# Layer 0 of a four-layer graph attention kernel: every fourth block of weights in three rounded passes, half the ring, and another order of the opening

## The chip, the core and the metric

The kernel runs on one core of a Trainium2 chip. The metric is the device time of one execution in microseconds, as the median of several runs. The engines are TensorE (PE, with its weight loads shown as PEld), VectorE (DVE), ScalarE (ACT), GpSimd (POOL) and SyncE (SP, which issues transfers).

## What is computed

Four graph attention layers act on x (8192 nodes by 128 features) with one adjacency matrix adj (8192 by 8192, int32). Layer 0 has no weight matrix; layers 1 to 3 multiply by a 128 by 128 matrix first. Cut to layer 0 and what surrounds it:

```python
h1 = h @ a[:d]; h2 = h @ a[d:]
e = leaky_relu(h1 + h2.T, negative_slope=0.01)
attention = softmax(where(adj > 0, e, NEG_BIG), axis=1)
return attention @ h
...
x = _layernorm(x + _L0_gnn_ref(x, adj, L0_gnn_a), axis=-1)
```

A row without any neighbour gets the mean of all rows.

## The kernel before

The nodes are cut into 64 blocks of 128. Sixteen superblocks of four blocks (512 nodes, four "tiles") are the outer loop of each layer, written out for the first and last and as a hardware loop between them; on PE and DVE the loop of layer 0 has two superblocks in its body. Inside a superblock the 64 blocks of neighbours are taken in four parts (`PARTS`) of eight chunks (`CHUNKS`) of two blocks.

In layer 0 the weights of a block of 128 neighbours against the 512 nodes are made by one DVE instruction (line 1015): the larger of a row value and a column value, times the 0/1 mask. The rows `w_rows` lie in SBUF, the mask too; in layers 2 and 3 the rows are read from PSUM. Two blocks make a `pair`, in a ring of `RING` = 8. PE multiplies each pair's tiles (line 785): a tile's 128 by 128 weights are loaded as the stationary operand, and `y` (the block's features times a column factor, with the factor itself as the 129th column) moves through it in f32. PE runs such a multiplication as two instructions with a weight load each. `pair_made` and `pair_free` count pairs both ways.

The mask of layer 0 is made on the way. SP loads adj in pieces of 128 by 2048 int32 (`load_piece`, line 292), four pieces for a part. DVE turns pieces 0 and 1 of a part to bytes (`compare_piece`, line 886) and ACT pieces 2 and 3 (`squash_piece`, line 460). PE transposes them (`turn_piece`, line 679) after the first four chunks of the part before, ACT copies the result out of PSUM (`keep_piece`, line 470), and SP saves the part to HBM for layers 1 to 3 (line 312). DVE starts a part only when its four pieces are kept.

Per superblock ACT also makes the diagonals from which PE spreads the next superblock's row values (`make_diag`, `spread_w`, `keep_w`), and the tail of the superblock before (division, residual, layer norm) runs in stages on DVE in part 1, with two small steps on POOL (`norm`), the scaling on ACT (`normalise`, line 580) and a running sum of the new rows on POOL (`add_new`, line 366, a 128x512 addition). POOL does little else in layer 0. In layers 2 and 3 it makes the low half of split weights (`low_weights`, line 377), a subtraction of the same shape.

The opening of layer 0 (`between(0)`) loads x, sums it on PE in four quarters (line 707, x as stationary operand and one column of ones moving), scores all rows on DVE (line 894), spreads the maximum (line 729), makes the exponents on ACT, and turns the first four mask pieces, all compared on DVE.

In layers 1 to 3 PE already uses operands rounded to fp32r ("rounded" here): the features are stationary there and 512 columns of weights move. Layer 1 takes both halves of the features (line 829), layers 2 and 3 three products for every second block (lines 842, 843 and 845).

Of the kernel before, what the change touches and what calls it, by code (L numbers as in the profile page):

```python
# [6 lines left out]
P = 128  # L7
# [6 lines left out]
RING = 8  # L14
QB = 4
# [10 lines left out]
VC = D + 1  # L26
DL = D - 1
# [21 lines left out]
def gat4(nc, x, adj, a0, w1, b1, a1, w2, b2, a2, w3, a3, out):  # L49
# [8 lines left out]
    with ExitStack() as ctx:  # L58
# [55 lines left out]
        with ExitStack() as stack:  # L114
            pair = sb("pair", [P, RING, 2, W], F32, stack)
            w_rows = sb("w_rows", [P, 2, W], F32, stack)
            y = sb("y", [P, NB, VC], F32, stack)
# [44 lines left out]
        piece_first = sem("piece_first")  # L162
        piece_squashed = sem("piece_squashed")
# [38 lines left out]
        y0_more = sem("y0_more")  # L202
        y_made = sem("y_made")
# [34 lines left out]
        T_SPREAD = ps[:, 5, 2 * P:3 * P]  # L238
# [30 lines left out]

        def split_count(l, s, c):  # L270

            return ((l - 2) * S + s) * NC + c
# [7 lines left out]
        def _(sp):  # L280
            def load_piece(s, m, t):
                g = s * PARTS + m
                if not (isinstance(g, int) and g == 0):

                    if t >= COMPARED:
                        if isinstance(g, int) and g == 1:
                            sp.wait_ge(piece_first, t - COMPARED + 1)
                        else:
                            sp.wait_ge(piece_squashed, (g - 2) * SQUASHED + t - COMPARED + 1)
                    else:  # L290
                        sp.wait_ge(piece_compared, (g - 1) * COMPARED + t + 1)
# [46 lines left out]
        def _(pool):  # L338
# [29 lines left out]
            def zero_sums(l):  # L368

                pool.wait_ge(x_summed, l + 1)  # L370
# [9 lines left out]
            def low_values(l, q):  # L380
# [21 lines left out]
            for l in range(LAYERS):  # L402
# [9 lines left out]
                if l == 0:  # L412
                    low_w(1, slice(TILES, 2 * TILES))
                    with pool.Fori(0, S - 2) as s:
                        low_w(s + 2, bass.ds(TILES * (s + 2), TILES))
                        norm(l, s)
                        add_new(l, s)
                    for s in (S - 2, S - 1):
                        norm(l, s)
                        add_new(l, s)  # L420
# [13 lines left out]
        def _(act):  # L434
# [18 lines left out]
            def squash_piece(s, m, t):  # L453
# [3 lines left out]
                if not (isinstance(g, int) and g == 0):  # L457
# [3 lines left out]
                    .then_inc(piece_squashed, 1)  # L461
# [28 lines left out]
            def make_diag(l, s):  # L490
# [17 lines left out]

                act.wait_ge(w_low_made, s + 1 if l == 0 else S + l - 1)
# [4 lines left out]
                last.then_inc(diag_made, 1)  # L514

# [9 lines left out]
            def between(l):  # L525
                if l:

                    act.wait_ge(x_kept, 16 * (l * S + 1))
                act.wait_ge(exponents_made, l + 1)
# [11 lines left out]
                if l == 0:  # L541
                    nc.scalar.activation(y[:, :, D], vcol[:, :], ACT.Copy).then_inc(y0_made, 1)
                if l == 0:
                    keep_w(l, 0)
                if l == 0:
                    act.wait_ge(half_made, 1)
                    for t in range(TILES):
                        keep_piece(0, 0, t)
                if l == 0:
                    act.wait_ge(mean_summed, 1)  # L550
                    nc.scalar.activation(mean[:, :], mean_sums(0), ACT.Copy).then_inc(mean_kept, 1)
# [38 lines left out]
            def values0(m):  # L590

                for k in range(PB * m, PB * (m + 1)):
                    done = nc.scalar.activation(y[:, k, 0:D], X[:, k, :], ACT.Identity, scale=vcol[:, k:k + 1])
                done.then_inc(y0_more, 1)

            def superblock0(s, first, last):

                for m in range(PARTS):
                    if first and m + 1 < PARTS:
                        values0(m + 1)  # L600
                    if m + 1 < PARTS or not last:
                        for t in range(TILES):
                            keep_piece(s if m + 1 < PARTS else s + 1, (m + 1) % PARTS, t)
                    if m + 2 < PARTS or not last:
                        for t in range(COMPARED, TILES):
# [543 lines left out]
```

## Time and profile before

| | us |
|---|---|
| median of three runs | 3347.16 |
| lowest and highest run | 3340.61, 3347.32 |
| the profiled execution, its time | 3347.44 |
| its span from first to last instruction | 3345.7 |
| PE busy, whole span | 3233.3 (97%) |
| DVE busy | 3080.6 (92%) |
| ACT busy | 1506.3 (45%) |
| POOL busy | 1637.5 (49%) |

Busy time is the union of an engine's instructions over the span. It does not say which engine sets the pace of a stage; for that the chain of waits and the windows of one stage are read. Layer 0 lies between some 49 and 1120 us.

### The profile page before, as it was taken

How to read it: one execution, taken by the hardware profiler on the slowest of the kernel's cores; microseconds unless marked ns; L12 is line 12 of the kernel's file. 1: busy time of each engine (PE TensorE's matmuls, PEld its weight loads, DVE VectorE, ACT ScalarE, POOL GpSimd, SP SyncE). 2: the span in 40 equal slices, each digit the busy share in tenths (PEclk: the TensorE clock that was granted, in tenths of full speed). 3: DMA queues.
4: the chain of work that ended last, by engine and by line, in shares of the span. 5: the costliest groups of instructions: out<-in, count | busy, mean ns of one | idle time of the engine just before them, and what ended most of it. 6: DMA issues, size and time to landing. Idle time of an engine off the chain costs nothing.

```text
span 3345.7 us, 57759 instructions
## 1 busy us (share of the span) xinstructions
PE 3233.3 (97%) x17085; PEld 2486.9 (74%) x17085; DVE 3080.6 (92%) x6612; ACT 1506.3 (45%) x2476; POOL 1637.5 (49%) x1276
## 2 busy tenths in 40 slices
PE   8999999999999799999899999999979999999998
PEld 8999999999999688888566555565545666666665
DVE  7888888898889799999899999999989999999998
ACT  4655565565555400000354444444436444444443
POOL 0100010011001322222488888888869887888886
PEclk9999999999999899999899999999989999999999
DMA  8887788887878243444222222222212222222220
GB/s 308 322 331 307 305 336 315 313 328 309 329 301 319 105 153 140 158 147 147 95 79 94 79 82 81 93 82 91 82 70 76 94 81 80 94 92 78 94 81 32
DMA packets 87502, 560.90 MB, mean 168 GB/s; under 512 B 10384, under 2 KB 11536, under 8 KB 21776
## 3 DMA queue, kind: packets, MB, share of 16 engines
q1 hardware_dynamic: 75840, 541.10, 42.8%
q10 hardware_dynamic: 11472, 17.44, 1.4%
q8 instruction: 98, 1.61, 0.2%
q14 instruction: 92, 0.75, 0.1%
HBM read 474.62 MB, written 71.30 MB: 163 GB/s over the span
## 4 chain that ended last, share of the span: by engine, by line
PE 72%; DVE 12%; issue 9%; POOL 6%; ACT 1%; DVEq 0%; DMA 0%; POOLq 0%; ACTq 0%
PE ps L785 28%; PE ps L835 14%; PE ps L829 14%; DVE split L1015 6%; POOL split_lo L377 5%; PE ps L845 4%; PE ps L843 4%; PE ps L842 4%; PE ps L679 3%; DVE full L1015 2%; PE ps L811 1%; DVE Z L894 1%; ACT Xnew L580 1%; PE ps L721 0%; DVE Z L1051 0%
## 5 line engine op out<-in xcount | busy, mean ns | idle before, releaser
L377 POOL TENSOR_TENSOR split_lo<-split,split_hi 128x512 fp32r<-128x512 f32 x1024 | 1297.4, 1296 | 284.8 <-ACT split_hi L628 280.3
L835 PE MATMUL ps<-full,y_full 128*128 128x512 f32 x2048 | 1048.4, 593 | 3.0 <-DVE full L1015 3.0
L785 PE MATMUL ps<-y,pair 128*128 128x129 f32 x8192 | 969.0, 276 | 3.2 <-DVE pair L1015 3.2
L628 ACT ACTIVATE split_hi<-split 128x512 fp32r<-128x512 f32 x1024 | 620.1, 628 | 739.6 <-DVE split L1015 717.6
L785 PEld LDWEIGHTS ps<-y,pair 128*128 128x128 f32 x8192 | 945.8, 193 | 5.4 <-DVE pair L1015 3.7
L842 PE MATMUL ps<-split_hi,y_split_r 128*128 128x512 f32 x1024 | 813.4, 794 | 0.0
L1015 DVE SCALAR_TENSOR_TENSOR full<-ps,ccol,mask 128x512 f32<-128x512 f32 x1024 | 761.1, 743 | 24.6 <-PE ps L835 2.9
L1015 DVE SCALAR_TENSOR_TENSOR split<-ps,ccol,mask 128x512 f32<-128x512 f32 x1024 | 759.1, 741 | 0.0
L1015 DVE SCALAR_TENSOR_TENSOR pair<-w_rows,ccol,mask 128x512 f32<-128x512 f32 x1024 | 705.0, 749 | 6.1 <-ACT mask L470 0.8
L829 PE MATMUL ps<-bits_r,y_r 128*128 128x512 f32 x2048 | 472.4, 391 | 9.6 <-POOL y_r L385 5.8
L829 PEld LDWEIGHTS ps<-bits_r,y_r 128*128 128x128 f32 x2048 | 384.5, 189 | 91.5 <-POOL y_r L385 10.5
L835 PEld LDWEIGHTS ps<-full,y_full 128*128 128x128 f32 x2048 | 383.8, 189 | 88.7 <-DVE y_full L989 4.4
L357 POOL TENSOR_TENSOR w_low<-wcol,w_high (+2 forms) x18 | 11.0, 613 | 883.8 <-ACT w_high L500 873.4
L470 ACT ACTIVATE mask<-ps 128x1024 uint16<-128x1024 uint16 x256 | 258.4, 1023 | 400.1 <-PE ps L679 356.7
L845 PE MATMUL ps<-split_lo,y_split_r 128*128 128x512 f32 x1024 | 412.2, 403 | 10.1 <-POOL split_lo L377 9.7
L843 PE MATMUL ps<-split_hi,y_split_r 128*128 128x512 f32 x1024 | 406.3, 397 | 0.0
L1012 DVE CAST bits_r<-mask 128x512 fp32r<-128x512 uint8 x1024 | 373.9, 436 | 10.8 <-PE ps L829 3.4
L842 PEld LDWEIGHTS ps<-split_hi,y_split_r 128*128 128x128 f32 x1024 | 194.0, 189 | 251.4 <-issue 184.9
L843 PEld LDWEIGHTS ps<-split_hi,y_split_r 128*128 128x128 f32 x1024 | 194.8, 190 | 242.8 <-issue 242.6
L350 POOL TENSOR_TENSOR rstd<-spread,power 128x4 f32<-128x4 f32 x64 | 76.7, 1198 | 425.2 <-DVE minus L1077 425.2
L886 DVE TENSOR_SCALAR bytes_in<-adj_in 128x2048 uint8<-128x2048 int32 x130 | 158.9, 1225 | 133.0 <-ACT mask L470 128.6
L845 PEld LDWEIGHTS ps<-split_lo,y_split_r 128*128 128x128 f32 x1024 | 192.3, 188 | 84.4 <-POOL split_lo L377 41.5
(115 smaller groups left out, 2056.5 us busy)
## 6 DMA issues: line engine op xcount, KB each, us to landing
adj_in<-in_adj_dram SPq DMA_DIRECT2D x256, 1024.0 KB, 7.3
mask<-mask_scratch SPq DMA_DIRECT2D x192, 1024.0 KB, 4.8
mask_scratch<-mask SPq DMA_DIRECT2D x64, 1024.0 KB, 4.2
X<-Xnew ACTq DMA_DIRECT2D x48, 256.0 KB, 4.1
X<-in_x_dram SPq DMA_DIRECT2D x4, 1024.0 KB, 11.8
out_dram<-Xnew ACTq DMA_DIRECT2D x16, 256.0 KB, 2.0
arows<-in_L_gnn_a_dram ACTq DMA_DIRECT2D x1, 128.0 KB, 6.3
W<-in_L_gnn_W_fc_dram ACTq DMA_DIRECT2D x1, 64.0 KB, 9.7
```

The lines of the kernel that those rows point to most:

```text
L377: nc.gpsimd.tensor_tensor(split_lo[:, c % RING, :], split[:, c % RING, :], split_hi[:, c % RING, :].bitcast(F32), ALU.subtract).then_inc(l ...
L470: nc.scalar.activation(halves[:, m, t, :], ps[:, 4 + t, :].bitcast(U16), ACT.Copy)\
L628: nc.scalar.activation(split_hi[:, c % RING, :], split[:, c % RING, :], ACT.Copy)\
L785: mm = pe.matmul(sums0(slot)[:, t, 0:VC], pair[:, c % RING, b, t * P:(t + 1) * P], y[:, PB * m + 2 * c + b, :], start=False, stop=end and ...
L829: mm = pe.matmul(to, y1_r[:, 2 * c + b, part, :], bits_r[:, c % RING, b, :], start=opens and b + part == 0, stop=ends and b + part == 2, s ...
L835: pe.matmul(to, y_full[:, c, :], full[:, c % RING, :], start=opens, stop=False, skip_group_check=True).then_inc(full_free, 1)
L842: pe.matmul(to, y_split_r[:, c, 0, :], high, start=False, stop=False, skip_group_check=True)
L843: pe.matmul(to, y_split_r[:, c, 1, :], high, start=False, stop=False, skip_group_check=True)
L845: pe.matmul(to, y_split_r[:, c, 0, :], low, start=False, stop=ends, skip_group_check=True).then_inc(split_free, 1)
L886: nc.vector.tensor_scalar(bytes_in[:, t, :], adj_in[:, t, :], 0.0, None, ALU.is_gt)\
L1012: done = nc.vector.tensor_copy(weights, bits)
L1015: done = nc.vector.scalar_tensor_tensor(weights, rows.rearrange("p (t i) -> p t i", t=TILES), ccol[:, bass.ds(PB * m + c * 2 + b, 1)], bit ...
```

## The change

In layer 0 the second block of every odd chunk, one block in four, is now split. ACT copies its weights to `high0` (rounded), POOL subtracts that from the weights to make `low0` (rounded), and PE multiplies three times for each tile: high weights by high y, high weights by low y, low weights by high y. `y` is divided accordingly: `y0` keeps three blocks of four in f32, and `y0_r` holds a rounded high and low half of the fourth, 130 columns wide (`VP`). DVE makes the low halves of y once, in the first superblock. The ring of pairs has 4 places (`RING0`) instead of 8, and `high0` and `low0` have 2 each. On ACT the new copies stand between the mask copies and squashes, and the diagonals of the next superblock are made in part 0, not 1. On POOL the steps `low_w`, `norm` and `add_new` stand behind subtractions.

In the opening the mean of x is summed on PE directly as rows (ones as stationary operand, 128 columns of x moving), before everything else and without the step on DVE; ACT squashes pieces 0 and 1 of the first part before the exponents, and DVE compares only pieces 2 and 3.

The core of the diff:

```diff
+RING0 = 4
+SLOTS0 = 2
+VP = D + 2
...
-            pair = sb("pair", [P, RING, 2, W], F32, stack)
+            pair = sb("pair", [P, RING0, 2, W], F32, stack)
+            high0 = sb("high0", [P, SLOTS0, W], F32R, stack)
+            low0 = sb("low0", [P, SLOTS0, W], F32R, stack)
...
+        def is_split0(c, b):
+            return b == 1 and c % 2 == 1
...
+            def low_weights0(s, m, j):
+                n = m * QUADS + j
+                pool.wait_ge(high0_made, split0_count(s, n + 1))
+                nc.gpsimd.tensor_tensor(low0[:, n % SLOTS0, :], pair[:, (2 * j + 1) % RING0, 1, :],
+                                        high0[:, n % SLOTS0, :].bitcast(F32), ALU.subtract).then_inc(low0_made, 1)
+
+            def superblock0(s, first, last):
+                for m in range(PARTS):
+                    for j in range(QUADS):
+                        low_weights0(s, m, j)
+                        if m == 0 and j == QUADS - 1 and not last:
+                            low_w(s + 1, bass.ds(TILES * (s + 1), TILES))
+                        if m == 1 and j == QUADS - 1 and not first:
+                            norm(0, s - 1)
+                        if m == 2 and j == 1 and not first:
+                            add_new(0, s - 1)
...
+            def high_weights0(s, m, c):
+                n = split0(m, c)
+                act.wait_ge(pair_made, s * NC + CHUNKS * m + c + 1)
+                nc.scalar.activation(high0[:, n % SLOTS0, :], pair[:, c % RING0, 1, :], ACT.Copy)\
+                    .then_inc(high0_made, 1)
...
+                    for t in range(TILES):
+                        if t in (1, 3):
+                            high_weights0(s, m, t + 2)
+                        if not end or not last:
+                            keep_piece(s if not end else s + 1, (m + 1) % PARTS, t)
+                        if first and not end:
+                            values0(m + 1, t)
+                    for t in range(COMPARED, TILES):
+                        if t == TILES - 1:
+                            high_weights0(s, m, CHUNKS - 1)
+                        if m + 2 < PARTS or not last:
+                            squash_piece(s if m + 2 < PARTS else s + 1, (m + 2) % PARTS, t)
+                    if m == 0 and not last:
+                        high_diag(0, s + 1)
+                    if not end or not last:
+                        high_weights0(s if not end else s + 1, (m + 1) % PARTS, 1)
+                    if m == 0 and not last:
+                        low_diag(0, s + 1)
...
-                    last = pe.matmul(X_SUM, X[:, b, :], ones[:, 0:1], start=b == 0, stop=b == NB - 1)
+                    last = pe.matmul(mean_sums(0), ones[:, :], X[:, b, :], start=b == 0, stop=b == NB - 1)
...
-                    sum_input(0)
-                    sum_input(1)
+                    for k in range(4):
+                        sum_input(k)
+                    for t in range(COMPARED):
+                        turn_piece(0, 0, t)
                     spread_tparts(0)
-                    sum_input(2)
+                    for t in range(COMPARED, TILES):
+                        turn_piece(0, 0, t)
                     spread_w(0, 0)
-                    sum_input(3)
-                    for t in range(TILES):
-                        turn_piece(0, 0, t)
...
-                            for t in range(TILES):
-                                mm = pe.matmul(sums0(slot)[:, t, 0:VC], pair[:, c % RING, b, t * P:(t + 1) * P],
-                                               y[:, PB * m + 2 * c + b, :], start=False,
-                                               stop=end and c == CHUNKS - 1 and b == 1, skip_group_check=True)
+                            if is_split0(c, b):
...
+                                pe.wait_ge(high0_made, split0_count(s, n + 1))
+                                for t in range(TILES):
+                                    for part in range(2):
+                                        pe.matmul(sums0(slot)[:, t, 0:VP], high[:, t * P:(t + 1) * P],
+                                                  y0_r[:, n, part, :], start=False, stop=False, skip_group_check=True)
+                                pe.wait_ge(low0_made, split0_count(s, n + 1))
+                                for t in range(TILES):
+                                    mm = pe.matmul(sums0(slot)[:, t, 0:VP], low[:, t * P:(t + 1) * P],
+                                                   y0_r[:, n, 0, :], start=False, stop=closes, skip_group_check=True)
```

## Rows read from the trace of the kernel before

**Rows 1.** Busy time by windows, layer 0: us, engine busy (x instructions), then means.

```profile
sum 600.00, PE 586.24 PEld 584.44 DVE 519.29 ACT 350.39 POOL 72.56; mean PE 195.41 PEld 194.81 DVE 173.10 ACT 116.80 POOL 24.19
```

**Rows 2.** The chain that ended last, 300 to 400: start us, us, what.

```profile
by line: PE ps L785 84.7%; PE ps L679 10.5%; issue 3.1%; PE ps L721 0.9%; PE ps L773 0.8%
...
365.70 1.79 PE ps L785 x16
...
367.49 0.44 PE ps L679 x4
...
381.75 3.14 issue
```

**Rows 3.** Groups by line, PE, 300 to 900: xcount | busy us, mean ns.

```profile
L785 PE MATMUL ps<-y,pair 128*128 128x129 f32 x4599 | 542.9, 276 | 0.0
```

**Rows 4.** Groups by line, whole span: a rounded stream and weight loads.

```profile
L829 PE MATMUL ps<-bits_r,y_r 128*128 128x512 f32 x2048 | 472.4, 391 | 9.6 <-POOL y_r L385 5.8 <-DVE bits_r L1012 3.8
...
L829 PEld LDWEIGHTS ps<-bits_r,y_r 128*128 128x128 f32 x2048 | 384.5, 189 | 91.5 <-POOL y_r L385 10.5 <-DVE bits_r L1012 1.9
...
L773 PEld LDWEIGHTS ps<-zeros 128*128 128x128 bf16 x32 | 2.8, 103 | 21.4 <-issue 21.2
```

**Rows 5.** Timeline, weight loads: start us, us from first start to last end.

```profile
8.82 13.73 PEld L707 LDWEIGHTS ps<-ones,X 128*128 128x128 f32 x64 [8.82 <-issue]
...
434.53 0.30 PEld L721 LDWEIGHTS ps<-w_diag,ones_r 128*128 128x128 f32 x2
```

**Rows 6.** Groups by line, POOL: whole span, then 1680 to 2500 (layer 2).

```profile
L377 POOL TENSOR_TENSOR split_lo<-split,split_hi 128x512 fp32r<-128x512 f32 x1024 | 1297.4, 1296 | 284.8 <-ACT split_hi L628 280.3
...
L366 POOL TENSOR_TENSOR xsums<-xsums,Xnew 128x512 f32<-128x512 f32 x16 | 21.3, 1334 | 1.8 <-ACT Xnew L580 1.8
```

**Rows 7.** Timeline, layer 0, POOL and DVE around one sum of new rows.

```profile
422.82 5.77 POOL L366 TENSOR_TENSOR xsums<-xsums,Xnew 128x512 f32<-128x512 f32 x1 [1.93 <-ACT Xnew L580]
...
421.41 6.05 DVE L1015 SCALAR_TENSOR_TENSOR pair<-w_rows,ccol,mask 128x512 f32<-128x512 f32 x9
...
428.96 1.23 DVE L886 TENSOR_SCALAR bytes_in<-adj_in 128x2048 uint8<-128x2048 int32 x1 [1.50 <-ACT mask L470]
```

**Rows 8.** Timeline, DVE and POOL where POOL's sum came first.

```profile
1313.05 1.38 DVE L894 SCALAR_TENSOR_TENSOR Z<-Xnew,arows 128x128 f32<-128x128 f32 x1
...
1315.24 0.28 DVE L894 SCALAR_TENSOR_TENSOR Z<-Xnew,arows 128x128 f32<-128x128 f32 x1
...
1085.20 4.41 DVE L1015 SCALAR_TENSOR_TENSOR pair<-w_rows,ccol,mask 128x512 f32<-128x512 f32 x5
...
1085.73 1.34 POOL L366 TENSOR_TENSOR xsums<-xsums,Xnew 128x512 f32<-128x512 f32 x1 [5.97 <-ACT Xnew L580]
```

**Rows 9.** Timeline, DVE: first instruction of each part, superblock from 445 us.

```profile
445.44 1.23 DVE L886 TENSOR_SCALAR bytes_in<-adj_in 128x2048 uint8<-128x2048 int32 x1 [2.67 <-ACT mask L470]
...
461.71 1.23 DVE L886 TENSOR_SCALAR bytes_in<-adj_in 128x2048 uint8<-128x2048 int32 x1 [2.09 <-ACT mask L470]
...
479.35 1.22 DVE L886 TENSOR_SCALAR bytes_in<-adj_in 128x2048 uint8<-128x2048 int32 x1
...
493.81 1.23 DVE L886 TENSOR_SCALAR bytes_in<-adj_in 128x2048 uint8<-128x2048 int32 x1 [1.51 <-ACT mask L470]
...
510.34 1.23 DVE L886 TENSOR_SCALAR bytes_in<-adj_in 128x2048 uint8<-128x2048 int32 x1 [2.71 <-ACT mask L470]
```

**Rows 10.** Who waited for whom, 300 to 900: us, times, longest.

```profile
DVE bytes_in L886 <- ACT mask L470: 74.1, 27, 7.9
```

**Rows 11.** Groups by line, ACT, whole span: the copy to rounded weights.

```profile
L628 ACT ACTIVATE split_hi<-split 128x512 fp32r<-128x512 f32 x1024 | 620.1, 628 | 739.6 <-DVE split L1015 717.6 <-PE ps L845 22.1
```

**Rows 12.** Timeline, the opening: first weights on PE, ACT's table load and squashes.

```profile
49.02 1.29 PE L785 MATMUL ps<-y,pair 128*128 128x129 f32 x8 [3.25 <-DVE pair L1015]
...
46.41 1.28 ACT L460 ACT_TABLE_LOAD   x1
...
47.71 3.90 ACT L460 ACTIVATE bytes_in<-adj_in,half 128x2048 uint8<-128x2048 int32 x2
```

More of the change, by code:

```diff
@@ L237, in gat4, with tparts @@
         X_SUM = ps[:, 3, 0:1]
-        T_SPREAD = ps[:, 5, 2 * P:3 * P]
+        def tparts(l):
+            return ps[:, 5 if l else 7, 2 * P:3 * P]
         def mean_bank(l):
@@ L412, in _ @@
                 if l == 0:
[L413 to L420, printed above, removed]
+                    superblock0(0, True, False)
+                    with pool.Fori(1, S - 1) as s:
+                        superblock0(s, False, False)
+                    superblock0(S - 1, False, True)
+                    norm(l, S - 1)
+                    add_new(l, S - 1)
                 elif l == 1:
@@ L456, in squash_piece @@
                 act.wait_ge(adj_loaded[t], 16 * (g + 1))
-                if not (isinstance(g, int) and g == 0):
+                early = isinstance(g, int) and g == 0
+                if not early:
                     act.wait_ge(piece_turned, TILES * (g - 1) + t + 1)
                 nc.scalar.activation(bytes_in[:, t, :], adj_in[:, t, :], ACT.Sigmoid, bias=half[:, :], scale=STEEP)\
-                    .then_inc(piece_squashed, 1)
+                    .then_inc(piece_early if early else piece_squashed, 1)
             def keep_piece(s, m, t):
@@ L528, in between @@
                     act.wait_ge(x_kept, 16 * (l * S + 1))
+                else:
+                    act.wait_ge(half_made, 1)
+                    for t in range(COMPARED):
+                        squash_piece(0, 0, t)
+                    for t in range(COMPARED):
+                        keep_piece(0, 0, t)
                 act.wait_ge(exponents_made, l + 1)
@@ L588, in normalise, with high_value0 @@
                         .then_inc(x_kept, 16)
[L590 to L594, printed above, removed]
+            def high_value0(m, j):
+                k = PB * m + QB * j + QB - 1
+                return nc.scalar.activation(y0_r[:, m * QUADS + j, 0, 0:D], X[:, k, :], ACT.Identity,
+                                            scale=vcol[:, k:k + 1])
@@ new lines, in values0 @@
+            def values0(m, j):
+                for b in range(QB - 1):
+                    k = PB * m + QB * j + b
+                    nc.scalar.activation(y0[:, full0(m, QB * j + b), 0:D], X[:, k, :], ACT.Identity,
+                                         scale=vcol[:, k:k + 1])
+                high_value0(m, j).then_inc(y0_more, 1)
+            def high_weights0(s, m, c):
[3 more added lines that the diff above has]
+                    .then_inc(high0_made, 1)
@@ L596, in superblock0 @@
             def superblock0(s, first, last):
+                if first:
+                    high_weights0(s, 0, 1)
                 for m in range(PARTS):
-                    if first and m + 1 < PARTS:
-                        values0(m + 1)
-                    if m + 1 < PARTS or not last:
-                        for t in range(TILES):
-                            keep_piece(s if m + 1 < PARTS else s + 1, (m + 1) % PARTS, t)
-                    if m + 2 < PARTS or not last:
-                        for t in range(COMPARED, TILES):
-                            squash_piece(s if m + 2 < PARTS else s + 1, (m + 2) % PARTS, t)
@@ L607, in superblock0 @@
-                    if m == 1 and not last:
-                        make_diag(0, s + 1)
+                    end = m == PARTS - 1
+                    for t in range(TILES):
[5 more added lines that the diff above has]
+                            values0(m + 1, t)
@@ L609, in superblock0 @@
+                    if m == 0 and not last:
+                        low_diag(0, s + 1)
+                    if m == 1 and not first:
+                        normalise(0, s - 1)
                     if m == 2 and not last:
                         keep_w(0, s + 1)
-                    if m == 1 and not first:
-                        normalise(0, s - 1)
             def tail(l, s):
@@ L1094, in superblock @@
                             compare_piece(s if m + 1 < PARTS else s + 1, (m + 1) % PARTS, c)
-                        step(l, s, slot, m, c, c % RING)
+                        step(l, s, slot, m, c, c % (RING if l else RING0))
+                        if l == 0 and first and m == 0 and c == 1:
+                            low_values0(0)
+                        if l == 0 and first and m + 1 < PARTS and c == CHUNKS - 1:
+                            low_values0(m + 1)
                         if l == 0 and first and CHUNKS * m + c in (8, 14, 20, 26):
```

126 lines of the change are left out of this document (89 added, 37 removed).

## The prediction

> **What bounds the kernel now.** I read the busy table by windows first, then the chain that ended last, then one superblock of layer 0 engine by engine. In the 600 us from 300 to 900 TensorE is busy 586, VectorE 519, ScalarE 350, GpSimd 73 [rows 1]. The chain of that stretch is TensorE alone: 84.7% the multiplication of line 785, 10.5% the transposes, 3.1% a gap that nothing in the profile ends [rows 2]. So layer 0 goes at TensorE's pace, and VectorE is next. 4599 multiply instructions of line 785 lie in those 600 us [rows 3] and a superblock has 512, so its period is 600 / (4599 / 512) = 66.8 us. Its four parts are each eight chunks of 1.79 us and four groups of transposes of 0.44 us [rows 2], 16.05 us; 4 x 16.05 is 64.2, and the rest is one spread of w, the opening of the sums and the gap at the loop's end (3.14 us at every second superblock, [rows 2]). The bound outside layer 0 is left alone.
>
> The profiled execution took 3347.44 us with a span of 3345.70; it stands 0.3 us above the median of the runs, so the sum is made on 3347.4. A difference below 0.2% (7 us) could not be told from no change.
>
> **TensorE: 16 blocks of each 64 in three passes.** A full block is 8 instructions (two for each of four tiles), 1.79 / 2 = 0.894 us, or 0.112 each. A split block is 12: four tiles times high x high, high x low, low x high, each with its own weight load. The trace has no rounded multiplication with 130 moving columns, so its pace is bounded. By columns alone it is 472.4 / 2048 = 0.231 us for 512 columns [rows 4], x 130 / 512 = 59 ns. By weight loads it is more: a rounded load shows 189 ns, a bf16 load 103 [rows 4], so the rounded one holds the array 86 ns longer; and two rounded loads of the same weights in a row end 0.30 us after the first began [rows 5], which leaves 0.30 - 0.19 = 0.11 us between their starts. Same weights were loaded twice there, so the double use of the high half saves no load. The sum of x, which moves one column only, is a stream bound by loads: 13.73 us for 64, 0.2145 us each [rows 5], twice 0.107, as half the clock would give; the profile records no clock so early, so that is a reading and not a row. I take 0.110, between 0.107 and the 0.112 of today's blocks, because the loads are nearest in kind. A split block is then 1.32 us, 0.426 more, and a part 16.05 + 4 x 0.426 = 17.75 us. Ends: 0.71 us (59 ns) and 1.39 us (0.116, a load and a little).
>
> The Trainium skill's page TensorE: Matmul & The Clock Gate, section Back-to-back issue gap, gives about 81 ns for a load and multiplication with 128 columns in a stream. The trace's 0.11 between rounded loads speaks against it. By it the split block would be 0.97 us and TensorE's share of the change +20 us instead of +109.
>
> **GpSimd and VectorE: 256 subtractions on a shared way to memory.** This is the term that I expect to decide. The low half is made by GpSimd, 128x512, the same shape as its subtraction in layers 2 and 3, where one takes 1.30 us, and as its sum of new rows, which takes 1.33 there [rows 6]. But in layer 0 that same sum took 5.77 us [rows 7]: it began at 422.82 while VectorE ran weights back to back, and ended at 428.58, 1.1 us after VectorE's last weight instruction ended at 427.46; VectorE's next began only at 428.96. The weights of layer 0 read both their rows and the mask from SBUF; those of layers 2 and 3 read the rows from PSUM. When GpSimd does get in, VectorE pays: two equal score instructions take 0.28 us, and 1.38 when GpSimd's sum lies over it [rows 8]; five weight instructions take 4.41 us with GpSimd's 1.34 in them [rows 8], where nine without take 6.05, 0.67 each [rows 7], which is 3.4 for five. So in layer 0 the two exclude each other, and each new subtraction costs VectorE 1.0 to 1.1 us. I take 1.1.
>
> On who goes first, the row shows VectorE going on for 4.6 us, some six instructions, after GpSimd had asked. The Trainium skill's page SBUF — State Buffer, section SBUF: two separate sides, has whichever of the two starts first hold the shared pair for its whole instruction. The trace agrees on exclusion, but not that the wait is one instruction. By the page the starved case below could not happen, and I give it less for that.
>
> VectorE's work in the superblock from 445.44 to 510.34, idle time before a part taken out [rows 9]: part 0 is 461.71 - 2.09 - 445.44 = 14.2 us, part 1 17.6 (the tail of the superblock before is in it), part 2 493.81 - 1.51 - 479.35 = 13.0, part 3 13.8. Four subtractions add 4.4 to each, and in part 2 the sum of new rows adds 1.1. In part 1 some of VectorE's work reads PSUM or has one operand, and dependent steps leave gaps; the part has 17.6 - 13.0 = 4.6 us more than part 2, and I let two subtractions hide in that at the most: 19.8 to 22.0, taken as 20.9. The parts become 18.6, 20.9, 18.5 and 18.2 us. All four exceed TensorE's 17.75. Sum 76.2, against 4 x 16.05 = 64.2 now; of the 66.8 - 64.2 = 2.6 us beside the parts I keep 2.2, since part 3 covers the spread of w: 78.4 against 66.8, or +11.6 us, x 16 = **+186 us**. The ends: if the subtractions cost VectorE nothing, 4 x 4 x 0.426 x 16 = +109; if each costs 1.3 and none hides in part 1, 19.4 + 22.8 + 19.5 + 19.0 = 80.7, or +258.
>
> **What else moves.** ScalarE gets 256 copies of 0.63 us [rows 11], 10 us in a superblock where it has 66.8 x 350 / 600 = 39 now: covered. In order, the copy for chunk 7 stands behind a squash of 1.95 us [rows 12], and in part 0 the copy for the next part behind a table load of 1.28 and the first half of w's diagonals; by the chunk times above TensorE needs these 2 to 4 us later, so I price it at nothing; without that cover 2 us a superblock, 32 in all. Norm, w's low part and the sum of new rows wait in GpSimd's queue behind subtractions; their readers are a part away: nothing. The ring of 4 pairs still holds 4 x 2 = 8 us of TensorE's work, and VectorE's lead is set today by the mask pieces (74.1 us of its waits in the 600, [rows 10]): nothing by itself. SP's loads wait on the same compares as now.
>
> **The opening.** TensorE's first multiplication of weights began at 49.02 us [rows 12]. Before it the sum of x was cut in two, its last half behind the scores, then all 16 transposes, and ScalarE's four mask copies. Now the sum runs first, two pieces are squashed and turned while the scores are still made, and x's mean needs no step on VectorE. If its pace doubles while 128 columns move (it stayed at 0.2145 while one moved), I reach the first multiplication some 10 us earlier; then chunk 1 needs a copy that stands behind the table load and two squashes (1.28 + 3.90 us, [rows 12]), and part of it goes back. If the pace stays the 128 instructions take 128 x 0.2145 = 27.5 us from 8.8, the spread maximum comes 10 us later, and nothing is won. I take -8; ends -10 and +3.
>
> Sum: 3347.4 + 186 - 8 = 3525 us.
>
> **Rivals.** (1) The subtractions find VectorE idle often enough to cost nothing, and only the weight loads count: 3347.4 + 109 - 8 = 3448. For it: in part 2 and 3 VectorE has room; against: the 5.77 us and the 1.38 us. Chance 0.18. (2) GpSimd is starved each time as its sum is today: 17 x 5.77 = 98.1 us a superblock with its sum, 31.3 more, +501, 3840. Against it: the ring of 4 soon fills, VectorE then stops and lets GpSimd in. 0.10. (3) A rounded pass with few columns runs at four times the column price, 0.23 us: 12 x 0.23 - 0.894 = 1.87, x 256 = +478, 3817. The rows with 512 columns show one pass. 0.03. (4) Faster: rounded loads hide behind the passes as bf16 loads do, so a split block is 12 x 0.059 = 0.71 us, 0.186 less, -48 in all, and the subtractions run in VectorE's pauses: 3347.4 - 48 - 8 = 3291. It decides below 0.0745 us an instruction (0.894 / 12), and only if both hold, since with VectorE's 1.1 us the parts stay at 18 and above. 0.06. (5) The pace falls right at that point: 3340, no change. 0.02. (6) The pace is 0.081 us and the subtractions are hidden: 3359, slower. 0.03. The Trainium skill's page on TensorE named above has that pace.
>
> **The numbers.** The forecast has 0.58, its own range 3450 to 3600. With rival 1 it holds 0.76; a range from 3430 to 3640 takes both and the near ends of the costs. Slower: 0.58 + 0.18 + 0.10 + 0.03 + 0.03 = 0.92; the same 0.02; faster 0.06.
>
> **What would show it.** Right: weight loads of rounded blocks 0.107 to 0.112 apart; GpSimd's new subtraction far over 1.3 us on the mean; weight instructions of VectorE with single ones near 1.8 us; TensorE waiting for the low half, and its busy share in layer 0 falling under 97%; the first multiplication near 39 us. Wrong in the main step: the subtraction at 1.3 us with VectorE's weights still 0.67 us apart. Wrong in the bound: TensorE with no waits and instructions 59 ns apart. Layers 1 to 3 should keep their lengths.

## The result and the profile after

The changed kernel takes 3510.33 us (median of 4 runs, 3508.07 to 3512.81), the kernel before 3344.15 in the runs beside them; the ratio is 1.0497 [1.0479, 1.0516]. That is 166 us slower, 15 us short of the forecast of 3525 and inside its range.

The busy table by windows, 300 to 900 us of the kernel after, answers [rows 1]:

```profile
sum 600.00, PE 573.28 PEld 567.92 DVE 568.91 ACT 369.86 POOL 232.42; mean PE 191.09 PEld 189.31 DVE 189.64 ACT 123.29 POOL 77.47
```

TensorE has fallen from 586 us to 573 (95.5%), VectorE has risen from 519 to 569 and GpSimd from 73 to 232. Two engines are now nearly full at once. The groups by line of the same stretch (count | busy, mean ns | idle before):

```profile
L1142 DVE SCALAR_TENSOR_TENSOR pair<-w_rows,ccol,mask 128x512 f32<-128x512 f32 x497 | 455.3, 967 | 24.3 <-PE ps L889 17.3 <-PE ps L893 4.1
L893 PE MATMUL ps<-y,pair 128*128 128x129 f32 x2974 | 374.9, 280 | 0.4
...
L426 POOL TENSOR_TENSOR low<-pair,high 128x512 fp32r<-128x512 f32 x124 | 201.8, 1628 | 347.2 <-ACT high L671 347.0
...
L889 PE MATMUL ps<-y_r,low 128*128 128x130 f32 x496 | 77.1, 278 | 14.9 <-POOL low L426 14.9
```

VectorE's weights in the same stretch of the kernel before:

```profile
L1015 DVE SCALAR_TENSOR_TENSOR pair<-w_rows,ccol,mask 128x512 f32<-128x512 f32 x575 | 395.8, 749 | 3.3
```

A superblock has 384 full-precision instructions of line 893 left, so its period is 600 / (2974 / 384) = 77.5 us; it was 66.8 by [rows 3], and 78.4 was forecast. Sixteen times 10.7 is 171 us: the loss lies in layer 0. The rest kept its length: from VectorE's first `bits_r` of layer 1 to the end it is 2215 us in both (3345.7 - 1130.5 and 3511.0 - 1296.1). VectorE makes the same 1024 pieces of weights in layer 0, but one takes 967 ns where it took 749 (4 x 0.218 = 0.87 us for each subtraction, since there are four pieces to one). The subtraction itself takes 1.63 us on the mean.

The timeline around the longest wait of a superblock, GpSimd first, then VectorE, then TensorE (start us, us from first start to last end):

```profile
461.10 1.27 POOL L426 TENSOR_TENSOR low<-pair,high 128x512 fp32r<-128x512 f32 x1 [3.86 <-ACT high L671]
466.21 1.72 POOL L426 TENSOR_TENSOR low<-pair,high 128x512 fp32r<-128x512 f32 x1 [3.83 <-ACT high L671]
470.96 2.90 POOL L426 TENSOR_TENSOR low<-pair,high 128x512 fp32r<-128x512 f32 x1 [3.02 <-ACT high L671]
```

```profile
458.95 1.42 DVE L1142 SCALAR_TENSOR_TENSOR pair<-w_rows,ccol,mask 128x512 f32<-128x512 f32 x2
...
461.27 2.32 DVE L1142 SCALAR_TENSOR_TENSOR pair<-w_rows,ccol,mask 128x512 f32<-128x512 f32 x2
...
464.06 5.08 DVE L1142 SCALAR_TENSOR_TENSOR pair<-w_rows,ccol,mask 128x512 f32<-128x512 f32 x6
469.07 1.22 DVE L994 TENSOR_SCALAR bytes_in<-adj_in 128x2048 uint8<-128x2048 int32 x1
470.20 1.41 DVE L1142 SCALAR_TENSOR_TENSOR pair<-w_rows,ccol,mask 128x512 f32<-128x512 f32 x2
471.53 1.22 DVE L994 TENSOR_SCALAR bytes_in<-adj_in 128x2048 uint8<-128x2048 int32 x1
472.66 3.07 DVE L1142 SCALAR_TENSOR_TENSOR pair<-w_rows,ccol,mask 128x512 f32<-128x512 f32 x3
```

```profile
454.52 2.00 PE L893 MATMUL ps<-y,pair 128*128 128x129 f32 x16
...
462.47 1.09 PE L885 MATMUL ps<-y_r,high 128*128 128x130 f32 x8
463.40 0.61 PE L889 MATMUL ps<-y_r,low 128*128 128x130 f32 x4
463.85 0.62 PE L770 MATMUL ps<-ident,bytes_in 128*128 128x128 f32 x4
...
471.13 1.09 PE L885 MATMUL ps<-y_r,high 128*128 128x130 f32 x8
473.92 0.66 PE L889 MATMUL ps<-y_r,low 128*128 128x130 f32 x4 [1.69 <-POOL low L426]
474.42 3.55 PE L893 MATMUL ps<-y,pair 128*128 128x129 f32 x16
```

Read three things there. Two weight instructions alone take 1.42 us; with the subtraction of 461.10 over them they take 2.32, and six take 5.08 with that of 466.21. At 470.96 it is GpSimd that is kept out: it ends at 473.86, 1.26 us (what an undisturbed one takes) after 472.60, so it got in as the compare of 471.53 ended. TensorE waits 1.69 us for that half. And the split block goes from 462.47 to 463.85: 1.38 us for 12 instructions, 0.115 each.

Behind that wait the same 16 multiplications take 3.55 us instead of 2.00. The windows say why (columns: stretch, its us, busy of the five engines, PEclk, DMA share, GB/s):

```profile
470.00:474.60 4.60, 2.91 (x27) 2.77 (x26) 4.60 (x6) 2.77 (x3) 3.64 (x2) 1.00 0.84 297
474.60:478.00 3.40, 3.40 (x18) 3.40 (x18) 3.40 (x5) 2.28 (x5) 2.83 (x3) 0.50 1.01 424
478.00:482.00 4.00, 4.00 (x38) 4.00 (x37) 3.34 (x5) 2.36 (x3) 1.71 (x2) 1.00 1.00 414
```

The granted clock stands at 0.50, 1.2 GHz, after the wait, and is back at 1.00 by 478. So TensorE's 95.5% holds slow work too. The half clock does not follow every time: behind the same wait of 1.70 us at 318.96 the clock stays at 1.00 and the 16 multiplications, from 319.46, take 2.00 us. Of 14 such waits between 150 and 1200 us, 10 have the half clock behind them.

The chain that ended last, 300 to 440:

```profile
by line: PE ps L893 37.5%; issue 21.7%; PE ps L885 11.1%; POOL low L426 10.6%; PE ps L770 6.7%; PE ps L889 6.7%; ACT bytes_in L507 2.5%; ACT L545 0.9%; PE ps L812 0.7%; PE ps L865 0.6%; ACT high L671 0.4%; POOL w_low L386 0.4%; POOLq L425 0
```

No line of VectorE's stands among these. From 319.6 to 365.6 us, in parts 2, 3 and 0, the chain is TensorE's without a wait; then it passes over ScalarE and, through part 1, from one subtraction of GpSimd's to the next. The 3 to 4 us between two of them stand there as "issue"; by GpSimd's timeline it waits in them for ScalarE's copies. So not every part has the same limit.

The opening, TensorE's timeline (answers [rows 12]):

```profile
8.85 16.90 PE L798 MATMUL ps<-X,ones 128*128 128x128 f32 x128 [8.85 <-DMA X<-in_x_dram]
25.58 0.60 PE L770 MATMUL ps<-ident,bytes_in 128*128 128x128 f32 x4
...
39.02 3.81 PE L893 MATMUL ps<-y,pair 128*128 128x129 f32 x16 [1.79 <-DVE pair L1142]
```

The first weights are multiplied at 39.02 us, 10.0 earlier than before.

### The profile page after: what moved, and what is told of

Its sections match the earlier page's. It is cut to its first block, busy times and chain, and to the rows that moved or that the text cites. A ratio compares the mean times of both kernels' runs of the same rounds, so it can differ in the third digit from the quotient of the medians.

```text
span 3511.0 us, 60859 instructions
## 1 busy us (share of the span) xinstructions
PE 3365.2 (96%) x18107; PEld 2611.9 (74%) x18107; DVE 3322.3 (95%) x6625; ACT 1654.3 (47%) x2740; POOL 2000.4 (57%) x1532
## 4 chain that ended last, share of the span: by engine, by line
PE 60%; issue 14%; DVE 11%; POOL 10%; ACT 4%; DMA 0%; DVEq 0%; POOLq 0%; SPq 0%; ACTq 0%
PE ps L943 13%; PE ps L893 13%; PE ps L937 13%; POOL split_lo L407 6%; DVE split L1142 5%; PE ps L885 4%; PE ps L953 4%; PE ps L951 4%; PE ps L950 4%; POOL low L426 3%; PE ps L770 2%; PE ps L889 2%; DVE full L1142 2%; ACT bytes_in L507 1%; PE ps L919 1%
## 5 line engine op out<-in xcount | busy, mean ns | idle before, releaser
L1142 DVE SCALAR_TENSOR_TENSOR pair<-w_rows,ccol,mask 128x512 f32<-128x512 f32 x1024 | 922.4, 952 | 59.8 <-PE ps L889 43.2
L426 POOL TENSOR_TENSOR low<-pair,high 128x512 fp32r<-128x512 f32 x256 | 418.6, 1635 | 733.6 <-ACT high L671 733.3
L893 PE MATMUL ps<-y,pair 128*128 128x129 f32 x6144 | 781.3, 282 | 4.4 <-DVE pair L1142 4.0
L893 PEld LDWEIGHTS ps<-y,pair 128*128 128x128 f32 x6144 | 744.3, 198 | 8.3 <-DVE pair L1142 6.6
L885 PE MATMUL ps<-y_r,high 128*128 128x130 f32 x2048 | 280.7, 280 | 1.6 <-issue 1.6
L671 ACT ACTIVATE high<-pair 128x512 fp32r<-128x512 f32 x256 | 159.9, 625 | 231.0 <-DVE pair L1142 230.3
```

The costliest lines, as they stand in the source:

```text
L426: nc.gpsimd.tensor_tensor(low0[:, n % SLOTS0, :], pair[:, (2 * j + 1) % RING0, 1, :], high0[:, n % SLOTS0, :].bitcast(F32), ALU.subtract). ...
L885: pe.matmul(sums0(slot)[:, t, 0:VP], high[:, t * P:(t + 1) * P], y0_r[:, n, part, :], start=False, stop=False, skip_group_check=True)
L893: mm = pe.matmul(sums0(slot)[:, t, 0:VC], pair[:, c % RING0, b, t * P:(t + 1) * P], y0[:, full0(m, 2 * c + b), :], start=False, stop=False ...
L1142: done = nc.vector.scalar_tensor_tensor(weights, rows.rearrange("p (t i) -> p t i", t=TILES), ccol[:, bass.ds(PB * m + c * 2 + b, 1)], bit ...
```

## The experiments

Theory A is the forecast's: VectorE and GpSimd exclude each other, and together they pace layer 0. Theory B, called S in the last three, is its rival: TensorE's own loads pace it, and the subtraction counts only where TensorE is seen to wait. Each edit is against the changed kernel unless it says otherwise.

**Two passes of three.**

```diff
-                                    for part in range(2):
+                                    for part in range(1):
```

> The changed kernel without the product of high weights and low y: a split block has 8 instructions instead of 12, everything else (copies, subtractions, waits) stays. Theory A, as forecast: VectorE and GpSimd together set the pace of a part (18.2 to 20.9 us), so the time stays near 3510, within 15 us. Theory B: TensorE's weight loads set it, and each of 16 x 16 x 4 instructions left out gives back 0.112 us: 115 us less, 3395, or down to the next bound, some 3395 to 3430.

3496.59 us, 1.045 [1.0434, 1.0466]. A third of the loads of each split block is gone, and only 14 us with it. The groups by line, 300 to 900, then the same stretch by windows, then the chain that ended last from 300 to 440:

```profile
L1142 DVE SCALAR_TENSOR_TENSOR pair<-w_rows,ccol,mask 128x512 f32<-128x512 f32 x504 | 480.1, 1006 | 13.3 <-PE ps L889 6.7 <-PE ps L893 3.7
L893 PE MATMUL ps<-y,pair 128*128 128x129 f32 x2990 | 376.9, 280 | 6.6 <-DVE pair L1142 4.5
```

```profile
sum 600.00, PE 530.79 PEld 514.80 DVE 584.01 ACT 370.30 POOL 233.92; mean PE 176.93 PEld 171.60 DVE 194.67 ACT 123.43 POOL 77.97
```

```profile
by line: DVE pair L1142 44.2%; issue 27.3%; PE ps L893 10.7%; DVE bytes_in L994 5.0%; PE ps L770 2.2%; PE ps L889 1.6%; DVE Z L1178 1.5%; PE ps L885 1.4%; DVE stats L1195 1.1%; DVE G L1170 0.8%; DVEq L1124 0.7%; DVE Z L1002 0.7%; DVE G L101
```

Over half of the chain is VectorE's now and a sixth TensorE's (27.3% is "issue", time that the profile puts to no wait), and VectorE is busy 97%. The period is 600 / (2990 / 384) = 77.1 us: what VectorE and GpSimd need with TensorE relieved. A subtraction costs VectorE 4 x (1006 - 749) = 1.03 us, inside the forecast's 1.0 to 1.1.

**No subtraction.**

```diff
-                pool.wait_ge(high0_made, split0_count(s, n + 1))
-                nc.gpsimd.tensor_tensor(low0[...], pair[...], high0[...], ALU.subtract)...
+                return
...
-                                high, low = high0[:, n % SLOTS0, :], low0[:, n % SLOTS0, :]
+                                high = low = high0[:, n % SLOTS0, :]
```

> The changed kernel without GpSimd's 256 subtractions: the third pass takes the high weights again, so the part of the result from the low weights is wrong in value and TensorE has the same 12 instructions. Theory A: TensorE's own pace is left, 4 x 17.9 + 2.2 = 73.8 us a superblock against 78.4, about 74 us less, 3436. Theory B: only the one stall of 2.0 us a superblock and the half clock behind it (3.4 us at half pace, 1.7 us) go, 16 x 3.7 = 59 less, 3451, with TensorE's waits at the low half gone and its share near 99%.

3452.78 us, 1.0318 [1.0302, 1.0335]; 57.6 us are the subtractions' beside all twelve instructions, and the other 109 us of the loss are there without any subtraction. The windows and TensorE's line of 300 to 900:

```profile
sum 600.00, PE 587.11 PEld 585.31 DVE 481.03 ACT 386.05 POOL 31.51; mean PE 195.70 PEld 195.10 DVE 160.34 ACT 128.68 POOL 10.50
```

```profile
L890 PE MATMUL ps<-y,pair 128*128 128x129 f32 x3102 | 385.7, 278 | 0.0
```

TensorE is full again and VectorE has a fifth of its time free. The time is B's 3451 and not A's 3436, but A took its 74 us from the forecast period of 78.4. Its 73.8 for TensorE alone came out at 600 / (3102 / 384) = 74.3, and from the measured 77.5 the difference is 16 x 3.7 = 59 us, 3451 by A too. So this run does not tell the two apart; the run before says that B's loads are not what holds the changed kernel.

**Both at once, and half a subtraction.** Two passes without the subtraction; and two passes with a subtraction of 256 columns in place of 512, where the last pass of tiles 2 and 3 takes the high weights. Both leave out part of the result.

> The changed kernel with 8 instructions for a split block and without GpSimd's subtractions (the product of high weights and low y and the low weights are left out); ScalarE's copies, their order and the ring of 4 stay. If the 3497 of the run with two passes is the pace of VectorE and GpSimd, it falls to TensorE's of before with the new opening, 3338 to 3348. Rival: the copies on ScalarE, which TensorE waits for in order, or the ring hold the pace; then it stays above 3450.

3346.95 us, 1.001 [1.0, 1.0019].

> The changed kernel with two passes (as e1) and subtractions of 256 instead of 512 columns, so that half of the low weights is left out too. If VectorE is held for as long as GpSimd works, each costs 0.55 us instead of 1.1, the parts become 16.4, 19, 16.3 and 16.5 and the superblock some 70.4 us, 110 us less than 3497: 3370 to 3400. If the cost is one of handing over, by the instruction, it stays within 30 us of 3497.

3384.37 us, 1.0116 [1.0099, 1.0133]. So the four corners are 3347 with neither, 3453 with the third pass alone (+106), 3497 with the subtraction alone (+150) and 3510 with both (+163). Two costs that added up would give 3603; the larger one hides nearly all of the other. Half the length of GpSimd's work costs 37 of the 150 us, inside the 3370 to 3400 expected if VectorE is held for as long as GpSimd works, and far from a price by the instruction.

**The subtraction on VectorE.**

```diff
+            def low_weights0(s, n):
+                c = 2 * (n % QUADS) + 1
+                dve.wait_ge(high0_made, split0_count(s, n + 1))
+                nc.vector.tensor_tensor(low0[:, n % SLOTS0, :], pair[:, c % RING0, 1, :],
+                                        high0[:, n % SLOTS0, :].bitcast(F32), ALU.subtract).then_inc(low0_made, 1)
```

It is called a chunk later, behind the weights of the next; GpSimd's is gone.

> The changed kernel, complete, but VectorE makes the low weights itself, each one chunk later, and GpSimd's subtractions are gone. A 128x512 f32 subtraction should cost VectorE 0.67 to 0.7 us as its weights do, less than the 1.1 it loses to GpSimd's: parts of 17.9 (TensorE), 20.4, 17.9 and 18.4, between the 3453 of the run without subtractions and 3495. Rival: VectorE now waits in order for ScalarE's copies, which stand behind squashes, and the time is 3510 or more.

3456.27 us, 1.0334 [1.0317, 1.0352]. VectorE makes all the low halves besides its own work, and the kernel is 54 us faster than with two engines on it. Timeline of VectorE and the chain from 300 to 440:

```profile
452.93 0.68 DVE L1123 TENSOR_TENSOR low<-pair,high 128x512 fp32r<-128x512 f32 x1
```

```profile
by line: PE ps L891 58.4%; PE ps L883 18.2%; PE ps L768 9.9%; PE ps L887 9.6%; issue 2.7%; PE ps L810 0.7%; PE ps L863 0.6%
```

One takes 0.68 us there; on GpSimd it cost VectorE 0.87 (in the changed kernel) to 1.03 (with two passes) without VectorE doing any of it. The chain is TensorE's but for 2.7%. So it is the exclusion, not the subtraction's work, that makes 54 of the 57 us between 3453 and 3510.

**64 columns instead of 130.**

```diff
-                                        pe.matmul(sums0(slot)[:, t, 0:VP], high[:, t * P:(t + 1) * P],
-                                                  y0_r[:, n, part, :], ...
+                                        pe.matmul(sums0(slot)[:, t, 0:VP // 2 - 1], high[:, t * P:(t + 1) * P],
+                                                  y0_r[:, n, part, 0:VP // 2 - 1], ...
```

> The changed kernel with 64 instead of 130 columns moving in the rounded passes (the other columns of the split blocks' products are left out). If the weight load sets the spacing of 0.112 us, the time stays within 5 us of 3510 and the spacing stays 0.107 to 0.112. If a rounded pass of few columns runs slower by the column (130 columns in 0.108 us would be two cycles each), the spacing halves and 3072 x 0.053 = 163 us could go, down to the next bound, 3350 to 3420.

3512.67 us, 1.0495 [1.0478, 1.0512]. The time alone could not tell, as VectorE's pace covers a gain of TensorE; its timeline can:

```profile
472.18 0.63 PE L889 MATMUL ps<-y_r,low 128*128 128x64 f32 x4
472.64 2.92 PE L893 MATMUL ps<-y,pair 128*128 128x129 f32 x24
```

(472.64 - 472.18) / 4 = 0.115 us with 64 columns, (463.85 - 463.40) / 4 = 0.113 with 130 in the changed kernel: the columns do not set the pace, and the load is what is left.

**The opening alone.** No block split, the ring of 8 kept; ScalarE's order and the place of the diagonals are the changed kernel's.

> All of the change but the split and the halved ring: the new opening, ScalarE's new order and diagonals in part 0, every block in f32, ring of 8. By the forecast's term 8 us less than the kernel before (ends 10 less, 3 more), 3336. By the trace of the changed kernel the first opening of the sums comes at 36.6 us instead of 45.1, 8.5 us earlier; rival: the first superblock gives it back, and it is level.

3337.72 us, 0.9968 [0.9957, 0.9979] (8 runs): 8.4 us faster than the kernel before beside it, and the fastest version of this study. From 300 to 900 it makes 4602 multiplications where the kernel before made 4599, so the gain is the opening's.

**The ring alone.** The kernel before with 4 places.

> The kernel before with a ring of 4 pairs in layer 0 and nothing else changed. As forecast: nothing, since VectorE's lead is set by the mask pieces; level within 7 us. Rival: the shorter lead shows as waits of TensorE in part 1, where VectorE has 17.6 us of work against 16.05, 1 to 2 us a superblock, 16 to 32 us slower.

3356.69 us, 1.0036 [1.0022, 1.0051]: 12 us slower, where the forecast had nothing.

**Is it the one late subtraction?** Theory S reads the 57 us off the timeline above: one wait in each superblock, and the half clock behind it. Three runs go at it. In the first VectorE makes just that one low half, in the second another one that nobody waited for:

```diff
+                        if (m, j) != (1, QUADS - 1):
+                            low_weights0(s, m, j)
...
+                        if l == 0 and m == 2 and c == 0:
+                            low_weights0(s, 2 * QUADS - 1)
```

> VectorE makes one of the sixteen low halves of a superblock, the one that took GpSimd 2.90 us at 470.96 and before which TensorE waited (the last of part 1); GpSimd makes the other fifteen. Theory A (VectorE and GpSimd, excluding each other, pace every part of layer 0): only a sixteenth of the exclusion goes, 57 / 16 = 4 us, so about 3507. Theory S (TensorE's loads pace layer 0 as in the run without subtraction, 3453, and what lies above them is this one stall per superblock and the slower clock behind it): the stall goes and the time falls to 3453 to 3470, TensorE's waits for the low half from 14.9 us in the 600 to under 5. Between: the stall moves to a neighbour, 3480 to 3500.

> The control of the run that moves the blocked subtraction: VectorE makes one other low half of a superblock, the last of part 0, which took GpSimd 1.54 us at 450.24 and which TensorE did not wait for. Theory A: the same gain as that run has, about 3507. Theory S: no gain, 3505 to 3515, with TensorE's waits for the low half near 15 us in the 600.

The first took 3542.04 us, 1.0584 [1.0565, 1.0603], the second 3507.65, 1.0486 [1.0463, 1.051]. Both theories allowed the second; neither had the first. GpSimd, VectorE and TensorE in its timeline:

```profile
482.80 5.58 POOL L427 TENSOR_TENSOR low<-pair,high 128x512 fp32r<-128x512 f32 x2 [4.41 <-ACT high L673]
```

```profile
480.65 5.38 DVE L1154 SCALAR_TENSOR_TENSOR pair<-w_rows,ccol,mask 128x512 f32<-128x512 f32 x8
488.36 2.46 DVE L1154 SCALAR_TENSOR_TENSOR pair<-w_rows,ccol,mask 128x512 f32<-128x512 f32 x2 [2.34 <-PE ps L894]
```

```profile
487.21 1.12 PE L894 MATMUL ps<-y_r,low 128*128 128x130 f32 x4 [2.88 <-POOL low L427]
```

The wait moved to a neighbour and grew. VectorE ran eight pieces in a row at full pace (0.67 us each) from 480.65 to 486.03; GpSimd's two, begun at 482.80, lasted 5.58 us, 3.0 more than two undisturbed ones, and VectorE itself stood still for 2.34. Moving one subtraction in sixteen cost 32 us. This superblock suggests that the loss lies in which of the two engines gets in, and when; no run parts that from what else the move changed.

In the third, ScalarE makes the copy for that subtraction ahead of two squashes, in part 1 only:

```diff
-                        if t == TILES - 1:
+                        if t == (COMPARED if m == 1 else TILES - 1):
```

> In part 1 ScalarE makes the copy for chunk 7 ahead of both squashes of the next pieces, not between them; the other parts keep their order, and no work is added or taken away. In the changed kernel that copy began at 470.27, when the squash before it (468.36, 2.00 us for two with the next) ended, although VectorE's weights for it were made by 469.14; GpSimd's subtraction began at 470.96 and lasted 2.90 us, since VectorE had started its next run. Theory A (VectorE and GpSimd pace layer 0 by their sum, 77.06 us a superblock as in the run with two passes): the order of ScalarE changes nothing that they must do, 3500 to 3512. Theory S (TensorE's loads pace it, and one late subtraction per superblock, with the clock behind it, makes the rest): the copy comes 0.5 to 1.1 us earlier, GpSimd gets in before VectorE's next run, the wait of 1.69 us goes, and the time falls to 3455 to 3490. If the squashes, now later, become late themselves, it rises above 3515.

3505.55 us, 1.0483 [1.0465, 1.05]. Who waited for whom from 300 to 900 (us, times, longest) in the changed kernel and in this run, and this run's chain from 300 to 440:

```profile
PEld ps L889 <- POOL low L426: 16.9, 14, 1.8
```

```profile
PEld ps L889 <- POOL low L426: 7.8, 16, 0.6
```

```profile
by line: DVE pair L1142 45.6%; issue 25.0%; PE ps L893 9.4%; DVE bytes_in L994 5.3%; PE ps L885 3.2%; PE ps L770 1.7%; DVE Z L1178 1.5%; PE ps L889 1.3%; DVE stats L1195 1.1%; DVE G L1170 0.8%; DVEq L1124 0.7%; DVE G L1016 0.7%; DVE Z L1002
```

The longest wait fell from 1.8 us to 0.6, and the time by 5, less than the 7 us that the forecast would tell from no change. S had 20 to 55 us for that. The wait was a symptom: with it gone, most of the chain is VectorE's, as in the run with two passes. S falls. Of A the exclusion stands; that it paces every part does not, as the starts of the parts below show.

## Why the forecast held, and where it did not

**TensorE's share.** Forecast 0.110 us an instruction and +109 us; 0.113 to 0.116 in the trace, and 117 us by the run without subtraction (3452.78 - 3344.2 + 8.4), of which up to 12 come with the shorter ring; against the run with neither it is 106. Rival 1's 3448 was nearly the time of the kernel without its subtractions. The columns do not set the pace (0.115 us with 64 of them, 0.113 with 130); the weight load is what is left. The Trainium skill's page TensorE: Matmul & The Clock Gate, section Back-to-back issue gap, with its 81 ns, would have made that share +20; no run here shows that pace for rounded weights, and rivals 4, 5 and 6 fall with it. Rival 3's 0.23 us falls too.

**The deciding term.** VectorE and GpSimd exclude each other, VectorE pays for each subtraction, and this passes TensorE's pace: so far the runs bear the forecast out. With TensorE relieved the price of a subtraction is 1.03 us and the period 77.1. In the change itself, where VectorE also waits for TensorE (17.3 and 4.1 us in the 600), they are 0.87 and 77.5; 1.1 and 78.4 were forecast. So the period grew by 10.7 us and not 11.6.

The step "all four exceed TensorE's 17.75" failed. VectorE's first compare of a part marks the part's start. Parts 1, 2, 3 and 0 and the next part 1, in the changed kernel and without subtraction, for a superblock without the loop's gap:

```profile
448.11 1.21 DVE L994 TENSOR_SCALAR bytes_in<-adj_in 128x2048 uint8<-128x2048 int32 x1
...
469.07 1.22 DVE L994 TENSOR_SCALAR bytes_in<-adj_in 128x2048 uint8<-128x2048 int32 x1
...
487.43 1.21 DVE L994 TENSOR_SCALAR bytes_in<-adj_in 128x2048 uint8<-128x2048 int32 x1
...
505.67 1.21 DVE L994 TENSOR_SCALAR bytes_in<-adj_in 128x2048 uint8<-128x2048 int32 x1
...
523.87 1.21 DVE L994 TENSOR_SCALAR bytes_in<-adj_in 128x2048 uint8<-128x2048 int32 x1
```

```profile
424.15 1.23 DVE L991 TENSOR_SCALAR bytes_in<-adj_in 128x2048 uint8<-128x2048 int32 x1 [0.30 <-ACT mask L515]
...
441.93 1.23 DVE L991 TENSOR_SCALAR bytes_in<-adj_in 128x2048 uint8<-128x2048 int32 x1
...
459.71 1.23 DVE L991 TENSOR_SCALAR bytes_in<-adj_in 128x2048 uint8<-128x2048 int32 x1 [0.30 <-ACT mask L515]
...
477.92 1.23 DVE L991 TENSOR_SCALAR bytes_in<-adj_in 128x2048 uint8<-128x2048 int32 x1 [0.28 <-ACT mask L515]
...
495.89 1.23 DVE L991 TENSOR_SCALAR bytes_in<-adj_in 128x2048 uint8<-128x2048 int32 x1 [0.28 <-ACT mask L515]
```

| us of a part | part 1 | part 2 | part 3 | part 0 |
|---|---|---|---|---|
| forecast | 20.9 | 18.5 | 18.2 | 18.6 |
| changed kernel | 21.0 | 18.4 | 18.2 | 18.2 |
| without subtraction (TensorE's pace) | 17.8 | 17.8 | 18.2 | 18.0 |
| two passes (VectorE's pace; 444.66, 466.05, 484.02, 501.83, 519.99) | 21.4 | 18.0 | 17.8 | 18.2 |

Only part 1, which also holds the tail of the superblock before, is VectorE's and GpSimd's by a margin: 16 x 3.2 = 51 of the 57.6 us. In the other three the two bounds lie within 0.4 us of each other, as TensorE's part is 16.05 + 4 x (1.38 - 0.894) = 18.0 us and not 17.75. That the forecast of those three came out is partly luck, since TensorE's pace gives nearly the same. Over the whole, TensorE alone needs 3453 and VectorE and GpSimd 3497, within 2% of each other, and the time lies 14 us above the larger.

Of what was to show it, the busy share under 97% came, and the single weight instructions near 1.8 us (2.32 for two, less one of 0.7, is 1.6). The subtraction "far over 1.3 us on the mean" did not come: 1.63. Mostly GpSimd gets in at once and VectorE pays, so the price stands in VectorE's row, not in GpSimd's. Rival 2, GpSimd starved, happened once or twice in a superblock (2.90 us, and 2.67 at 489.56) and not sixteen times, and its longest from 300 us on is 2.90. The Trainium skill's page SBUF — State Buffer, section SBUF: two separate sides, has the one that starts first hold the pair for its instruction. Exclusion agrees. That the other then waits for one instruction only was the forecast's reading, and it does not hold: GpSimd stood behind two of VectorE's at 470.96 (the second of 470.20 and the compare), and behind a run of some five in the experiment with one half on VectorE. In [rows 7] it was seven and not six (4.64 us of 0.67 each).

**What was priced at nothing.** The ring of 4 was the miss: 12 us when it was halved alone, where the argument was that VectorE's lead is set by the mask pieces [rows 10]. With 4 places that run's VectorE waits 5.9 us for mask pieces in the 600 instead of 74.1, and 54.5 us for places that TensorE frees: the ring had become the limit. Its two superblocks of the loop last 135.5 us from gap to gap, where the kernel before has 134.4; eight times that is some 9 of the 12. What the shorter lead costs in the change beside the other two bounds was not measured. The copies themselves cost nothing that shows: 3346.95 for two passes without subtraction is 3344.2 + 12 - 8.4 within 1 us. Their order has a price in part 1, where the cover of 2 to 4 us was gone: the copy at 470.27 stood behind a squash though its weights were there by 469.14. Put right, it gave some 5 us of the 32 that were its end.

**The opening.** -8.4 measured, -8 forecast, and the first weights at 39.02 us where "near 39" was written. The pace while 128 columns move did not double, though: (25.58 - 8.85) / 128 = 0.131 us against 0.2145 [rows 5], so the 8 us came out with less than they were worked out from.

**What stays open.** How the last 14 us between 3497 and 3510 divide among TensorE's waits, the half clock behind them and VectorE's waits for a free place; and why the half clock follows 10 of 14 equal waits. GpSimd's step for w's low half, which stands ahead of part 1's first subtraction, does not delay it: it is done at 454.30, and GpSimd then waits 1.38 us for ScalarE's copy before it subtracts at 455.68.

## What to carry to other kernels

Moving work to an idle engine is not free when it reads and writes the memory that the busiest engines read: price it on the engine that it shuts out, in that engine's row. Two bounds within a few per cent of each other are told apart by relieving each alone and both together; here +106 and +150 came to +163. And they are told apart stage by stage: a forecast that agrees where both bounds agree shows nothing, and here they differ in part 1 alone. A wait seen on the pacing engine can be a symptom: take it away before its length is booked as the cost.

## What the runs showed of the hardware

A wait of 1.69 us on TensorE was followed by a granted clock of 0.50 from 474.60 to 478.00, and 16 multiplications took 1.55 us longer: nearly the wait's own length again. Behind 4 of 14 such waits the clock stayed at 1.00 and the 16 took 2.00 us, so the price is not a fixed one. The compare, which reads one operand, is shut out by GpSimd's subtraction as the weights are: 2.29 us at 508.34, beside the subtraction of 507.80, where one alone takes 1.22. And two engines on one job were slower than one: 3510 us with the subtraction on GpSimd, 3456 on VectorE, where 0.68 us of its own time takes the place of 0.87 us of being shut out.
